# Local attention in two layers: normalise the weights before they are transposed, and let the value product write head columns on partitions

**Profile.** One profiled execution on the slowest core, in us unless ns is written; L12 is line 12 of the kernel. 1 busy time (PEld: TensorE's weight loads), 2 busy tenths in 40 slices (PEclk: granted clock), 3 DMA queues, 4 the chain that ended last, 5 costly groups with the idle time before them and its releaser, 6 DMA issues.

```text
span 365.0 us, 12750 instructions; the slowest of 8 cores (357.8 to 365.0 us)
## 1 busy us (share of the span) xinstructions
PE 323.5 (89%) x5266; PEld 226.1 (62%) x5266; DVE 251.0 (69%) x494; ACT 217.6 (60%) x462; POOL 160.7 (44%) x201
## 2 busy tenths in 40 slices
PE   6999798699979998799989998888998998988895
PEld 3586676586867796575756676543334567765343
DVE  4525728447735899979898875457678997753865
ACT  2485658366944587347649687443446968865330
POOL 0002018002473497898977773000059989800000
PEclk9899969989998999999999999999999999999999
DMA  7952537603680464002020210000004102000002
GB/s 178 260 151 66 146 113 191 220 4 69 156 285 5 108 181 109 18 28 60 2 60 3 61 46 3 16 0 0 0 2 88 31 3 60 16 16 3 0 0 59
DMA packets 33608, 25.72 MB, mean 70 GB/s; under 512 B 21648, under 2 KB 29200, under 8 KB 33424
## 3 DMA queue, kind: packets, MB, share of 16 engines
q1 hardware_dynamic: 33552, 24.90, 25.7%
HBM read 15.92 MB, written 5.25 MB: 58 GB/s over the span
## 4 chain that ended last, share of the span: by engine, by line
PE 55%; DVE 15%; issue 9%; ACT 9%; POOL 6%; DMA 3%; SPq 1%; DVEq 0%; POOLq 0%; ACTq 0%
ACT rowmem L1498 9%; PE banks L637 6%; PE banks L841 6%; PE banks L935 5%; PE banks L897 3%; PE banks L787 3%; PE banks L945 3%; PE banks L915 3%; PE banks L871 3%; PE banks L883 3%; PE banks L650 3%; PE banks L851 2%; PE banks L764 2%; POOL rowmem L588 2%; PE banks L663 2%
## 5 line engine op out<-in xcount | busy, mean ns | idle before, releaser
L1498 ACT ACTIVATE rowmem<-banks 128x512 f32<-128x512 f32 x194 | 116.2, 642 | 82.8 <-PE banks L637 16.8
L1498 ACT ACTIVATE rowmem<-banks,nb,rs 128x128 f32<-128x128 f32 x128 | 47.0, 484 | 3.8 <-DVE nb L1292 3.8
L841 PE MATMUL banks<-WQKV,rowmem 128*128 128x512 f32 x88 | 43.7, 604 | 1.0 <-DVE rowmem L1377 0.8
L637 PE MATMUL banks<-rowmem,early 128*64 128x64 f32 x1024 | 36.9, 234 | 5.3 <-issue 4.7
L1803 POOL TENSOR_TENSOR rowmem<-rowmem,ROT 128x1024 f32<-128x1024 f32 x16 | 37.7, 2360 | 7.5 <-DVE rowmem L1276 7.3
L637 PEld LDWEIGHTS banks<-rowmem,early 128*64 128x64 f32 x1024 | 34.2, 147 | 9.6 <-issue 8.5
L1749 POOL TENSOR_TENSOR rowmem<-rowmem,KEEP 128x512 f32<-128x512 f32 x16 | 20.6, 1305 | 41.6 <-DMA KEEP<-shares_d 31.5
L1498 ACT ACTIVATE rowmem<-rowmem 128x512 f32<-128x512 f32 x60 | 35.9, 625 | 0.9 <-DVE rowmem L1166 0.3
L1769 POOL TENSOR_TENSOR rowmem<-rowmem 128x512 f32<-128x512 f32 x14 | 18.8, 1345 | 37.4 <-DVE rowmem L1174 37.3
L1761 POOL TENSOR_TENSOR rowmem<-rowmem 128x512 f32<-128x512 f32 x14 | 19.2, 1372 | 16.2 <-DMA rowmem<-gz_d 11.0
L1284 DVE TENSOR_REDUCE fmax<-banks 128x8 f32<-128x1024 f32 x16 | 19.6, 1222 | 9.0 <-PE banks L871 8.9
(11 more groups left out here) (135 smaller groups left out, 639.6 us busy)
## 6 DMA issues: line engine op xcount, KB each, us to landing
v_d<-rowmem SPq DMA_DIRECT2D x8, 512.0 KB, 4.4
rowmem<-v_d SPq DMA_DIRECT2D x32, 128.0 KB, 3.7
rowmem<-rowmem SPq DMA_DIRECT2D x28, 130.0 KB, 2.3
rowmem<-gz_d SPq DMA_DIRECT2D x28, 128.0 KB, 3.8
WQKV<-in_wqkv SPq DMA_DIRECT2D x2, 768.0 KB, 7.2
early<-in_wout SPq DMA_DIRECT2D x2, 512.0 KB, 11.8
W<-in_w SPq DMA_DIRECT2D x1, 682.0 KB, 5.1
X<-in_x SPq DMA_DIRECT2D x2, 256.0 KB, 4.1
```

The source lines that it names most:

```text
L637: last = mm(tile[half_rows(a), cl * 64:(cl + 1) * 64], weights[:, ch * DK:(ch + 1) * DK], hT[b][:, g * NPG:(g + 1) * NPG, a, :].rearrange( ...
L841: mm(tile[:, :], RS[b][:, t * P:(t + 1) * P], WQKV[:, l, w * INNER:(w + 1) * INNER], start=True, stop=True).then_inc(ready[b], 1)
L1498: return nc.scalar.activation(o, i, func, **kw)
```

**Starting point.**

| what | value |
|---|---|
| median time, 2 runs | 370.89 us (369.45 to 372.33) |
| the profiled execution | 367.26 us, span of its slowest core 365.0 us |
| spans of the 8 cores | 357.8 to 365.0 us |
| TensorE matmul (PE) busy | 323.5 us (89%), weight loads (PEld) 226.1 us |
| VectorE (DVE) busy | 251.0 us (69%) |
| ScalarE (ACT) busy | 217.6 us (60%) |
| GpSimd (POOL) busy | 160.7 us (44%) |
| DMA | 33608 packets, 25.72 MB |

**Reference program.**

```python
# first attention, over 8 segments of 64 tokens, 16 heads of 64
z = z + sk.sum(axis=-2, keepdims=True)                 # Z, a running sum for each head column
att_mem = (sq @ mem) / (sq @ z)
mem = mem + einsum('bhsd,bhsv->bhdv', sk, v)
att = gate * att_mem + (1.0 - gate) * att_dot
...
# each of the 2 layers: 8 heads of 64, windows of 64 that also see the window before
sim  = einsum('bhwid,bhwjd->bhwij', bq, bk)            # masked
attn = softmax(sim, axis=-1)
out  = einsum('bhwij,bhwjd->bhwid', attn, bv)
x = x + o @ wo
x = x + (a * gelu(g)) @ w2 + b2                        # after a layer norm and w1
```

**Modification.** In the layers the exp instructions also give the sums of their rows (`accum_out`). VectorE inverts them, and Pf is divided in place before it is transposed: in layer 0 by one VectorE instruction, in layer 1 by two on GpSimd. The value product then has the values as the stationary operand, so that head columns come out on partitions, in one bank; ScalarE copies it straight to FQT. The transposes OT, their copies' source, the ones column of the values and the division after O are gone. In the first attention Z comes out as 128x64 and not 128x128, from products with 64 columns (twice as many), and its spread through DRAM reads 2 KB in a piece where it read 1 KB. The lists of banks and turns are made anew for every engine.

```diff
-                for q in range(ZQ):
-                    last = mm(tile[q * P // ZQ:(q + 1) * P // ZQ, 0:2 * DK], SELE[:, g * GS + m, :],
-                              SK[b][:, m, 2 * q:2 * q + 2, :].rearrange("p a t -> p (a t)"),
-                              start=(m == 0), stop=(m == GS - 1))
+                for a in range(2):
+                    for q in range(ZQ):
+                        last = mm(tile[q * 2 * ZR:(q + 1) * 2 * ZR, 0:DK], SELE[:, g * GS + m, (1 - a) * ZR:(3 - a) * ZR],
+                                  SK[b][:, m, 2 * q + a, :], start=(m + a == 0), stop=(m + a == GS))
...
 def f_open(b, l, i, par):                       # PE
-    pe.wait_ge(*s_fexp.of(b, 2 * (l * NT + i) + par + 1))
+    pe.wait_ge(*s_pn.of(b, 2 * (l * NT + i) + par + 1))
...
 def f_read(b, l, i):                            # PE
-    tiles = [f_begin(b, "O", l, i, par) for par in range(2)]
-    for par in range(2):
-        for hp in range(HP):
-            for wp in range(2):
+    tile = f_begin(b, "O", l, i)
+    for hp in range(HP):
+        for wp in range(2):
+            for par in range(2):
                 v = (FVS, FV)[wp][b]
-                last = mm(tiles[par][half_rows(wp), hp * (DH + 1):(hp + 1) * (DH + 1)],
-                          PTf[b][:, par, hp, wp * 64:wp * 64 + 64], v[:, i, 2 * hp + par, :], start=True, stop=True)
+                last = mm(tile[half_rows(par), hp * P + wp * WIN:hp * P + (wp + 1) * WIN],
+                          v[:, i, 2 * hp + par, :], PTf[b][:, par, hp, wp * WIN:(wp + 1) * WIN], start=True, stop=True)
-def f_rows(b, l, i):                             # PE
-    pe.wait_ge(*s_on.of(b, l * NT + i + 1))
-    tile = f_begin(b, "OT", l, i)
-    for hp in range(HP):
-        last = nc.tensor.transpose(tile[:, hp * P:(hp + 1) * P],
-                                   on[b][:, 2 * hp:2 * hp + 2, :].rearrange("p a d -> p (a d)"), ID[:, :])
...
-def f_read(b, l, i):                             # DVE
-    v.reciprocal(recO[b][:, :, :], o[:, :, :, DH])
-    v.tensor_tensor(on[b].rearrange("p (a z) d -> p z a d", z=2), o[:, :, :, 0:DH],
-                    recO[b][:, :, :].unsqueeze(3).broadcast_to([P, 2, 4, DH]), ALU.mult)
+def f_weights(b, l, i):                          # DVE
+    dve.wait_ge(*s_fexp.of(b, 2 * j + 2))
+    v.reciprocal(recP[b][:, :, :], sums[b][:, :, :]).then_inc(s_rp[b], 1)
+    if l == 0:
+        v.tensor_tensor(Pf[b][:, :, :, :], Pf[b][:, :, :, :], recP[b][:, :, :].unsqueeze(3).broadcast_to([P, 2, HP, P]), ALU.mult)
+def f_weights(b, l, i):                          # POOL, layer 1 alone
+    for par in range(2):
+        pool.wait_ge(*s_rp.of(b, j + 1))
+        g_.tensor_tensor(Pf[b][:, par, :, :], Pf[b][:, par, :, :], recP[b][:, par, :].unsqueeze(2).broadcast_to([P, HP, P]), ALU.mult)
...
 def f_exp(b, l, i, par):                        # ACT
-             scale=rs[...], bias=nb[b][:, par, hp:hp + 1])
+             scale=rs[...], bias=nb[b][:, par, hp:hp + 1], accum_out=sums[b][:, par, hp:hp + 1])
 def f_rows(b, l, i):                            # ACT
-    copy(FQT[...], f_bank(b, "OT", l, i)[...])
+    copy(FQT[...], f_bank(b, "O", l, i)[...])
```

More of the change, by code:

```diff
@@ L42 @@
 ZQ = 4
-ZC = P // ZQ // (2 * NSEG)
+ZR = 2 * NSEG
 VW = DK + 1
@@ L86, in shape_constants @@
     ident = np.eye(P, dtype=np.float32)
-    sel_e = np.zeros((P, NSEG, ZC, NSEG, 2), np.float32)
+    sel_e = np.zeros((P, NSEG, 3, NSEG, 2), np.float32)
     for h in range(2):
         for n in range(NSEG):
-            sel_e[h * 64:(h + 1) * 64, n, :, n:, h] = 1.0
+            sel_e[h * 64:(h + 1) * 64, n, 1, n:, h] = 1.0
     i = np.arange(WIN)[:, None]
@@ L99, in shape_constants @@
     mask = np.stack([np.concatenate([m0, m0], 0), np.concatenate([m, m], 0)], 1).astype(np.float32)
-    return ident, sel_e.reshape(P, NSEG * P // ZQ), np.ascontiguousarray(mask)
+    return ident, sel_e.reshape(P, NSEG * 3 * ZR), np.ascontiguousarray(mask)
 class Signal:
@@ L141, in attention_tiles @@
         for i in range(NT):
-            out += one("F", "qkT", l, i) + [both("F", "S", l, i)] + one("F", "PT", l, i) + [both("F", "O", l, i)]
+            out += one("F", "qkT", l, i) + [both("F", "S", l, i)] + one("F", "PT", l, i) + [[("F", "O", l, i)]]
     return out
@@ L154, in output_tiles @@
     for l in range(DEPTH):
-        out += [[("F", "OT", l, i)] for i in range(NT)] + [[("F", kind, l)] for kind in ("wo", "ln", "lnT")]
+        out += [[("F", kind, l)] for kind in ("wo", "ln", "lnT")]
         for c in range(3):
@@ L191 @@
 BANKS = 8
-PAIRED = ("S", "A2", "A1", "MEM", "O", "out")
+PAIRED = ("S", "A2", "A1", "MEM", "out")
 SP_STREAMS, PE_STREAMS = 2 * B + 1, 4 * B
@@ L199 @@
 TILE_BANKS = (
[L200 to L204, removed]
+    "0545062341234560237574576031045670375256741240123567012301650145673174023473401701745016723052301673"
@@ L205 @@
+    "0451267014567036746023672315426704301352670123671047453245316745102456723052326102345670125670142350"
+    "7012360123645610652305123670123576237203471541503150351623607014522366100145476236170523607064236441"
+    "5770456352013027645341047101624357601253046262670131545067070454502204150453007445067034570260674530"
+    "6445231042372623417530421653756740236723")
 SP_TURNS = (
-    "2430101400410212020123431442043441324440044231404311302201212123333401302103011201201014101111310000"
-    "0230100103131132000311200204101031130112120")
+    "0014410044123203122001203423011320414444434024443411200431222323113340101013023110011010131102200101"
@@ L208 @@
+    "103032000122230101103310021402013211130034100111")
 PE_TURNS = (
[L209 to L216, removed]
-DVE_TURNS = (
[L218 to L224, removed]
@@ L225 @@
-ACT_TURNS = (
[L226 to L232, removed]
+    "0000000111110011001010112110002601000166341100003221027214172700400612111631000404231332015505314701"
@@ new lines @@
+    "4250733611432514134046252102351410450214721564750501113242342505312140435354043344725235231515410500"
+    "5055220332225311011211333333222222333333220222233333122324333454544445455555545411001110102013313000"
+    "1221133033332202202123333332222223333332202222333522254545555545444444551451100110011110110170611101"
+    "1111060001010110170011114111111111101110011101111111171116101110101141011311111501410415000113130101"
+    "0101111106111011711141110020111000000001111111200110101110132000002000100004101117201501015010000010"
@@ new lines @@
+    "0001300404035551014001100010000000000131001000120011153241013610203104610140710100244010002002010530"
+    "250100300505034043000005221000000000005")
+DVE_TURNS = (
+    "4404554450655074466455444111006002735070252645564675422110044116331175220077565456110583031221848967"
+    "8084808331122460084005776732532969544599590920249314316007221153115342227720113320217120233245545400"
+    "3333033133543014514501015155100110401510101001100110010010111112222222323333333323232325544555444105"
+    "5511440104101510158501444010105101015401010101010011003633330013431232210321222131101202020032110311"
+    "2333128321211991911712101481100170101125000110110110001151105011221001117000121100110001200111129001"
+    "0101100011041401010247111130081630301000001001401000302081010280001121103019131013741200005210103706"
+    "00396000331231205342110201031030111600030011216102000")
@@ new lines @@
+ACT_TURNS = (
+    "4454445544545450445554544544400544446665400572157585462735514404644415501655064724410574546365254151"
+    "3517414250502254467008853554776314255053396657047145495910044166242575375214122115546074322753004354"
+    "6554433330671204574511557051544013550110100132011061002713021113223322233355445554447555476145456551"
+    "0441700154454130112405657100414301102100101103286101130014021131312200001333231451403020160233033010"
+    "1804121700122172150101330311633012116033010121023112024021175100031029012331011223933233210130113710"
+    "3201311212811256323023121192660300322232230122320233221120113433033233313301083071000225002332028522"
+    "1122020030332209020333197431012012333422230032222910032233202823222320")
@@ L233 @@
 POOL_TURNS = (
[L234 to L237, removed]
+    "2224605420321435340158032132451880838884825380842222226704513066533120513272323032147320473123323221"
+    "5433332315523325322430354514130323332222535313323420234232543775323662125024213775333234664225227754"
@@ L240, in adaln_block @@
+    "6640776621100665502423113310156281641686031310510032144032312808230010000141713037130623600322321201"
+    "16310412052883502123120")
 def adaln_block(nc, x, wq, wk, wv, wout, betas, wqkv, qsc, ksc, wo, lng, lnb, w1, b1, w2, b2, c, wmod,
@@ L266, in adaln_block @@
         ID = sb("ID", [P, P])
-        SELE = sb("SELE", [P, NSEG, P // ZQ])
+        SELE = sb("SELE", [P, NSEG, 3 * ZR])
         KEEP = sb("KEEP", [P, HH, DK])
         still = KEEP[:, :, :].rearrange("p h d -> p (h d)")
-        GATE = sb("GATE", [P, 2, DK])
+        GATE = sb("GATE", [P, DK])
         MOD = sb("MOD", [P, B, 6])
@@ L321, in adaln_block @@
```

(63 more changed lines are left out.)

22 lines of the change are left out of this document (6 added, 16 removed).

**Effect.** Change in run time: +9.3%.

The changed kernel takes 403.87 us (402.67 to 405.06, 2 runs) against 370.89 us: 1.093 times the time of before, with a 95% interval of 1.072 to 1.113. In the profiled execution (405.06 us) the slowest core spans 403.3 us.

What follows compares the result with a forecast made beforehand. The prediction took TensorE to bound the kernel where the change acts, with no engine far behind. It summed 370.9 - 12 - 2 + 6 + 6 = 368.9 us and predicted 369 us, with a range of 358 to 379 us.

Steps and rivals of the forecast that it cites:

- If PE alone set the pace, the gain is 12 us: Layers: removing 64 transposes OT, 10.1 us busy with 1.8 us of waits before them, gains 12 us on PE.
- 6 us back in layer 1, since POOL is full: Layer 1 attention: POOL gets 16 products, 20.4 us, mostly run later; division between exp and transposes; 6 us lost.
- 6 us back in layer 0 for DVE's products and the sums: Layer 0: DVE's products cost 4 us more, exps also give sums at unknown cost; 6 us lost for both.
- The sums: Exps on ACT: 0.1 us more for each of 128 uses up its idle 1.5 us in 10; no row showed the cost.
- No term for the merge: Order on all engines: the forecast's sum holds no cost for merging the streams into new lists.
- The first attention: First attention: shorter waits for Z gain a guessed 2 us.
- My way to a slower kernel: Both layers: POOL paces layer 1, sums lengthen exps by some 0.2 us; about 380 us; slower by over 2%: 0.24.

**Why the prediction was wrong.**

The forecast was 369 us, within 2% of before, from 12 us gained on TensorE, 2 us in the first attention, and 12 us given back. Measured were 403.9 us. The gain did not come, the layers gave back about 18 us for sums and division, and a further 12 us had no term.

**Main cause.** The change moves the normalisation from behind the value product into the loop that paces the two layers: scores, maxima, exp, transposes, product. With the lists of turns that were made for it, the layers take 30.2 us longer (160.8 to 191.0 us). Of these 18.4 us go with the row sums and the division: with both left out of the changed kernel the layers took 172.6 us. With the sums alone added to the kernel before, its layers became 9.5 us longer; with the sums alone left out of the changed kernel they became 10.7 us shorter; with the division alone left out 6.9 us shorter. An estimated 7 of the 18.4 us come by way of TensorE's granted clock, which was 1.00 in the layers before and 0.88 to 0.96 in the changed kernel: the same PE instructions kept PE busy 69.7 and 77.5 us in the two layers (medians), against 64.8 and 71.0 us at a clock of 1.00 with sums and division left out, and between cores of one run that differ in clock each us of this kind lengthened a layer by 0.7 to 0.9 us.

The other 11.8 us stay when both are left out. They are not the wait of the first transposes for both halves of a tile: with that taken away too the layers took 172.5 us. They go with the lists made anew. Without sums and division layer 0 took 79.8 us in the new order on the core at full clock (median of all 81.2 us), and 74.5 us in the old one. In the layers PE waited 10.9 to 12.7 us for ScalarE before it could make scores, against 1.4 us in the kernel before and 2.1 us in the old order without the transposes of O; in the changed kernel it waited 13.1 to 18.2 us there, and on the core looked at 3.0 us for VectorE's division. On core 0 most of these waits end with a ScalarE copy right behind eight exps. No run moved that copy alone. The two orders compared also differ in Z, in which engine copies the product O, and in small reciprocals and copies that only the new one still ran, so the merge is not shown alone. The whole change in the old order took 237.2 us in the layers, at a granted clock of 0.80 to 0.84 there, and 454 us in all, with one placement of the division tried; whether a better order exists is open.

**"If PE alone set the pace, the gain is 12 us": the step that failed.** PE was busy 9.74 us in 10, and I took that for a bound and the transposes' 10.1 us + 1.8 us of waits for a gain. With the transposes taken out in the old order layer 0 took 74.5 us, against 73.6. PE worked 4.4 us less in a stretch of 74 us and idled as much more. On the cores with a granted clock of 0.97 or more the whole kernel spanned 359.9 us, against 361.8 us for the kernel before: a gain of about 2 us and not 12. A high busy share didn't show that PE's time was the path. That the loop through VectorE, ScalarE and PE was, is shown for the exps (0.7 us more in each of the 16 tiles lengthened the layers by 9.5 us) and argued for the rest.

**"6 us back in layer 1, since POOL is full": mis-sized, by another cause.** Sums and division cost layer 1 9.2 us. The division, POOL's 16 products of 1.04 us, is 2.4 us when left out alone, and the sums 6.5 us. The prediction charged the sums in layer 0 only, though 64 of the 128 exps are in layer 1: a term put at nothing without a reason.

**"6 us back in layer 0 for DVE's products and the sums": mis-sized.** It was 9.2 us, 4.5 with the division left out alone and 4.2 with the sums left out alone.

**The sums.** I wrote that 0.1 us more for each exp would use up ScalarE, and named 0.2 us as the danger. Measured are some 0.09 us between starts. This was about right in size, yet I charged it as a share of an engine's idle time, where it lengthens the exps of each tile by 8 x 0.09 = 0.7 us with PE and VectorE waiting behind them.

**No term for the merge.** I took the new lists as neutral. Without sums and division they go with 11.8 us more in the layers, less by the estimated 1.7 us that are the clock's.

**The first attention** was to gain 2 us. Its median is 5.2 us longer. Whether the new Z or the merge does it wasn't tried; in the four profiles with the old order of this stage it took 174.6 to 176.2 us, in the five with the new one 177.8 to 184.3 us. The granted clock bears on it: of the cores at 0.98 in this stage, those of the kernel before took 172.5 to 175.8 us and those of the changed kernel 175.0 to 176.4 us. It isn't all, as a core at 0.98 took 183.5 us in the run with neither sums nor division.

**The other side.** My way to a slower kernel said 380 us by engines other than PE as pacemakers. The direction was that of the result, the mechanism not: ACT was busy 52.6 us, DVE 60.5 and POOL 35.5 of 91 us in layer 0 of the changed kernel, and none of them was full.

**What to carry to other kernels.**

When several engines hand a tile around in a loop and each shows a high busy share, price a change by the length of the loop (here 2.9 us between the last exp and the transposes in one tile, where they had overlapped), not by the busy time that an engine saves. Work behind the loop can be nearly free, as the transposes of O were in the old order, and work put into it is paid for each tile. Where the order is fixed by lists, treat a new list as a change of its own with its own price, and look at what stands right behind the longest instructions in it: here a copy behind eight exps was what the next scores waited for. Before crediting a saved operation, look whether the engine's next instruction waits for itself or for someone else.

**What the runs showed of the hardware that I had not expected.**

- A sum asked of an ACTIVATE is an instruction of its own, 210 ns in the rows, but it overlaps the ACTIVATEs around it: exps start every 0.44 us and not every 0.34 us. The rows' sum overstates the cost: 39.4 us by the rows, 9.5 us in the layers' length with the sums alone added to the kernel before.
- A VectorE instruction on 128x8 elements that reads two SBUF operands took 2.31 us where it mostly takes 0.17 us, while GpSimd ran a 128x1024 product (from 211.31 us, 2.35 us long); both ended within 0.03 us of each other (211.31 + 2.35 and 211.38 + 2.31 us), and ScalarE's exps waited 2.51 us for it. These 16 instructions together took 8.5 to 12.3 us on the cores of the changed kernel and 3.4 to 3.6 us before. The Trainium skill ("SBUF — State Buffer", section "Who interferes with whom") says that a VectorE instruction with two SBUF inputs contends with a GpSimd instruction that reads SBUF; the trace agrees. With neither sums nor division they still took 6.8 to 7.3 us, so part of what the new order costs may lie there, and with the division alone left out 6.0 to 6.7 us, so part of what the division costs may lie there too. Neither was isolated.
- The granted clock was lower where PE idled more: 0.89 in a stretch from 205 to 235 us on core 0 of the changed kernel, where PE was busy 18.90 of 30 us, and 1.00 in the same stretch of the kernel before with 25.09 us busy. With the same PE instructions PE was then busy longer (69.7 us at 0.94 to 0.96 in layer 0 of the changed kernel, 64.8 us at 1.00 on a core of the kernel without sums and division). By the estimate from such cores some 9 of the 30.2 us of the layers go this way.
